# A transformer layer on eight cores rewritten: transposed data flow, projections between attention steps, ternary weights made in SBUF

### What is the reference?

```python
def _quantize(w):
    gamma = jnp.mean(jnp.abs(w))
    return jnp.clip(jnp.round(w / (gamma + 1e-8)), -1.0, 1.0)
def _bitlinear(x, w):
    return jnp.matmul(x, _quantize(w).T)

xn = _layernorm(x)
q, k, v = (xn @ w.T + b for each of wq, wk, wv), split into 32 heads
q, k = apply_rope(q), apply_rope(k)
scores = jnp.where(causal, q @ k.T / 8, -inf)
s = (softmax(scores) @ v) @ wo_w.T + wo_b
hidden = sigmoid(_bitlinear(xn, w1)) * _bitlinear(xn, w2)
g = _silu(_bitlinear(hidden, w3))
return x + s * g
```

### What was edited?

The program is new. The host lays the weights out in tiles of the transposed form and gives x also transposed; the result comes back transposed. Layer norm is followed at once by the projections of v (8 heads) and of q and k (2 heads). Attention then runs in 640 steps of one key tile for a pair of heads, two steps to a round; after each round a generator gives TensorE up to 10 matmuls (8 in the last quarter) of the next pair's q and k or of the next group's v. Scores of the two heads use rows 0 to 63 and 64 to 127 of the array, context and row sums use pieces of 32 columns. Diagonal tiles are computed only where they are not masked. The output projection is run beside the summing of |w3|. In the up-projection tiles of w1 and w2 are loaded in f32 and quantized in SBUF by three VectorE instructions; w3 is quantized beside it and goes through HBM in bf16. All 2048 columns of the sequence are done with one load of each weight; the intermediate of the first 512 columns stays in SBUF, the rest is stored and loaded again, and lies in SBUF whole through the down-projection.

```diff
+    def norms(p, xi, t_sq4):
+        b = pick()
+        for j in range(4):
+            t = mm(ps_p[b][32 * j:32 * j + 32, :], IND[:, :], SQ[xi * 4 + j][:, :], True, True,
+                   [t_sq4[j], t_pfree[b], t_ind], inc=(j == 3))
...
+    def qk_block(p, xi, tb, sqs):
+        b = pick()
...
+        for dt in range(DT):
+            t = mm(ps_p[b][:, :], WQK[p % 2][:, xi * 2048 + dt * 128:xi * 2048 + (dt + 1) * 128],
+                   XNT[:, dt * L + tb * 512:dt * L + (tb + 1) * 512], dt == 0, dt == DT - 1,
+                   w if dt == 0 else (), inc=(dt == DT - 1))
+            if dt < DT - 1:
+                yield
...
+    def scores(g):
+        p, qb, kt = steps[g]
+        c0 = max(0, kt - 4 * qb) * 128
+        for h in range(2):
+            hs = slice(64 * h, 64 * h + 64)
+            ts.append(mm(ps_s[g % 2][h][:, c0:512], ROT[p % 2][1][hs, kt * 128:(kt + 1) * 128],
+                         ROT[p % 2][0][hs, qb * 512 + c0:(qb + 1) * 512], True, True,
+                         [t_e.get((g - 2, h)), t_rope[(p, 0, qb)], t_rope[(p, 1, kt // 4)]], inc=True))
...
+        for h in range(2):
+            ex = EXP[g % 4][h]
+            t_e[(g, h)] = act(lambda e, h=h, ex=ex: e.activation(
+                ex[:, c0:512], ps_s[g % 2][h][:, c0:512], AF.Exp, bias=NEG[p % 2][:, h:h + 1],
+                scale=0.125), [ts[h], t_neg[p], t_ctxp.get(g - 4)])
+            if kt >= 4 * qb:
+                t_m[(g, h)] = po(lambda e, ex=ex: e.tensor_tensor(
+                    ex[:, c0:c0 + 128], ex[:, c0:c0 + 128], UT[:, :], ALU.mult),
+                    [t_e[(g, h)], t_ut])
...
+    def context(g):
...
+        for h in range(2):
+            for q in range(2):
+                col = kt * 512 + (p % 4) * 128 + 64 * h + 32 * q
+                mm(ps_c[64 * h + 32 * q:64 * h + 32 * q + 32, c0:512], vb[:, col:col + 32],
+                   EXP[g % 4][h][:, c0:512], kt == 0, last,
+                   [t_m[(g, h)], t_v[(p // 4, kt)], t_cfree[0]])
...
+        for i, (h, q, lo) in enumerate(jobs):
+            t = mm(ps_u[64 * h + 32 * q:64 * h + 32 * q + 32, lo - 256 * q:256], ONB[:, :],
+                   EXP[g % 4][h][:, lo:256 * q + 256], kt == 0,
+                   kt == 4 * qb + (1 if q == 0 else 3), [t_ufree[0], t_onb], inc=(i == len(jobs) - 1))
...
+        if last:
+            tr = dve(lambda e: e.reciprocal(REC[i][:, :], ps_u[:, 0:256]), [t, t_rec_free[i]])
+            tc = dve(lambda e: e.tensor_copy(RAW[i][:, :], ps_c[:, :]), [t, t_raw_free[i]])
+            t_ufree[0] = tr
+            t_cfree[0] = tc
...
+        rate = 10 if gv < 4 else 8
+        for m in range(20):
+            run_due()
+            scores(g)
+            scores(g + 1)
+            for k in prev:
+                context(k)
+            prev = [g, g + 1]
+            g += 2
+            fill(rate)
+            if m % 2 == 0 or p % 4 == 3:
+                gamma_red()
+                gamma_load()
...
+    def g3_load():
+        i = g3["load"]
+        if i < 88:
+            t_g3l[i] = dma("po", f"g3{i % 2}", G3[i % 2][:, :],
+                           bass.AP(w3_in, i * 131072, [[1024, 128], [1, 1024]]),
+                           [t_g3r.get(i - 2), t_last_ctx])
...
+    for n, (mo, tb) in enumerate(order):
+        drain_gen(o_block(mo, tb))
+        for _ in range(2):
+            g3_red()
+            g3_load()
...
+    def ternary(out, src, wi, waits):
+        a = dve(lambda e: e.tensor_scalar(out, src, INV[:, wi:wi + 1], 192.0, ALU.mult, ALU.add),
+                waits)
+        c = dve(lambda e: e.tensor_scalar(out, out, 191.0, 193.0, ALU.max, ALU.min), [a])
+        c = dve(lambda e: e.tensor_scalar(out, out, 192.0, None, ALU.subtract), [c])
...
+    for ht in range(HT):
+        for tb in range(TB):
+            for wi in range(2):
+                b = (2 * u + wi) % 8
+                for dt in range(DT):
+                    t = mm(banks[b][:, :], WB[(2 * ht + wi) % 4][:, dt * 128:(dt + 1) * 128],
+                           XNT[:, dt * L + tb * 512:dt * L + (tb + 1) * 512], dt == 0, dt == DT - 1,
+                           [t_wb[2 * ht + wi], t_bfree[b]] if dt == 0 else (), inc=(dt == DT - 1))
...
+            if tb == 0:
+                w_quant(2 * ht + 2)
+                w_load(2 * ht + 5)
...
+    units = [(m, tb) for tb in range(TB) for m in range(2)] + [
+        (m, tb) for m in range(2, MT) for tb in range(TB)]
...
+    for v, (m, tb) in enumerate(units):
+        for ht in range(HT):
+            w = []
+            if ht == 0:
+                w = [t_w3[m], t_bfree[b], t_up_dve]
+            if tb > 0 and ht % 11 == 0:
+                w = w + [t_hid[(tb, ht // 11)]]
+            t = mm(banks[b][:, :], W3[m % 2][:, ht * 128:(ht + 1) * 128],
+                   HID[tb][:, ht * 512:(ht + 1) * 512], ht == 0, ht == HT - 1, w, inc=(ht == HT - 1))
```

More of the change, by code:

```diff
@@ L12 @@
 AX = mybir.AxisListType
[L13 to L33, removed]
+L = 2048
+D = 2048
+H = 5632
+NP = 16
+DT = 16
+HT = 44
+MT = 16
+TB = 4
+LT = 16
+ENGS = ("sy", "act", "pe", "dve", "po")
 class Prog:
@@ L60, in tok @@
[L60 to L109, removed]
+        for s in ("pe", "act", "dve", "po"):
+            self._sem(s)
+    def _sem(self, name):
+        if name not in self.sems:
+            self.sems[name] = self._es.enter_context(self.nc.semaphore("S_" + name))
+            self.cnt[name] = 0
@@ new lines, in emit, with dma @@
+    def emit(self, eng, fn, waits=(), inc=True):
+        ws = [w for w in waits if w is not None and w[1] > 0]
+        if inc:
+            self.cnt[eng] += 1
+        self.items[eng].append((ws, fn, self.sems[eng] if inc else None, 1))
+        return (eng, self.cnt[eng])
+    def dma(self, eng, slot, out, in_, waits=()):
+        self._sem(slot)
+        ws = [w for w in waits if w is not None and w[1] > 0]
+        self.cnt[slot] += 16
+        self.items[eng].append((ws, lambda e: e.dma_start(out=out, in_=in_), self.sems[slot], 16))
+        return (slot, self.cnt[slot])
@@ L1148, in build_nc @@
-    if pend_ost[0] is not None:
-        po_, pou, pxb = pend_ost[0]
-        t_od = P.dma("sw", po_, oub[pxb][:, :], waits=[pou])
-        t_oub_free[pxb] = t_od
-        pend_ost[0] = None
-    P.emit("po", lambda e: e.nop(), waits=P.qtok("sw") + P.qtok("sq"))
-    with nc.allow_low_precision(reason="bf16 transposes and bf16 staging by design"), \
+    pe = lambda fn, waits=(), inc=True: P.emit("pe", fn, waits, inc)
+    act = lambda fn, waits=(): P.emit("act", fn, waits)
+    dve = lambda fn, waits=(): P.emit("dve", fn, waits)
@@ new lines, in build_nc, with at @@
+    po = lambda fn, waits=(): P.emit("po", fn, waits)
+    dma = P.dma
+    base = (nc.sbuf_base + 63) // 64 * 64
+    def at(name, off, cols, dt, rows=128):
+        return nc.alloc_sbuf_tensor_at(name, [rows, cols], dt, offset=base + off)
+    O_VB0, O_VB1, O_WV, O_WQK, O_G = 0, 16384, 32768, 49152, 65536
+    O_XNT = 90112
+    O_T, O_ROT, O_SST = 155648, 157696, 174080
+    O_EXP, O_CTX, O_GAM, O_SM = 176128, 184320, 196608, 204800
+    assert base + O_SM + 8000 <= nc.sbuf_top, (base, nc.sbuf_top)
@@ new lines, in build_nc, with small @@
+    REC = [at(f"REC{i}", O_CTX + 8192 + 1024 * i, 256, F32) for i in range(2)]
+    CO = [at(f"CO{i}", O_CTX + 10240 + 1024 * i, 512, BF16) for i in range(2)]
+    GAM = [at(f"GAM{i}", O_GAM + 4096 * i, 1024, F32) for i in range(2)]
+    o = O_SM
+    sm = {}
+    def small(name, cols, dt, sz):
+        nonlocal o
+        sm[name] = at(name, o, cols, dt)
+        o += (cols * sz + 31) // 32 * 32
+        return sm[name]
+    ID = small("ID", 128, BF16, 2)
+    UT = small("UT", 128, BF16, 2)
+    IND = small("IND", 32, BF16, 2)
@@ new lines, in build_nc @@
+    ONB = small("ONB", 32, BF16, 2)
+    ONF = small("ONF", 128, F32, 4)
+    BQK = small("BQK", 32, F32, 4)
+    BV = small("BV", 16, F32, 4)
+    BO = small("BO", 16, F32, 4)
+    GACC = small("GACC", 264, F32, 4)
+    GSM = small("GSM", 8, F32, 4)
+    INV = small("INV", 4, F32, 4)
+    NM = [small(f"NM{i}", 2, F32, 4) for i in range(2)]
+    NB = small("NB", 256, F32, 4)
+    MX = small("MX", 4, F32, 4)
+    NWT = small("NWT", 8, F32, 4)
+    NEG = [small(f"NEG{i}", 2, F32, 4) for i in range(2)]
@@ new lines, in build_nc, with mm @@
+    ps_p = [es.enter_context(nc.psum_tensor(f"pP{i}", [128, 512], F32)) for i in range(2)]
+    es_t = contextlib.ExitStack()
+    ps_t = [es_t.enter_context(nc.psum_tensor(f"pT{i}", [128, 1024], BF16)) for i in range(2)]
+    es_t.close()
+    ps_c = es.enter_context(nc.psum_tensor("pC", [128, 512], F32))
+    ps_u = es.enter_context(nc.psum_tensor("pU", [128, 512], F32))
+    def mm(out, lhsT, rhs, start, stop, waits=(), inc=False, skip=False):
+        return pe(lambda e: e.matmul(out, lhsT, rhs, start=start, stop=stop,
+                                     skip_group_check=skip), waits, inc)
@@ new lines, in build_nc, with load_x @@
+    t_id = dma("sy", "c_id", ID[:, :], id_in.ap())
+    t_wv = {}
+    XS = 3
+    t_x = {}
```

(282 more changed lines are left out.)

1450 lines of the change are left out of this document (412 added, 1038 removed).

### Where does the old version spend its time?

One profiled execution on the slowest core, in us unless ns is written; L12 is line 12 of the kernel. 1 busy time (PEld: TensorE's weight loads), 2 busy tenths in 40 slices (PEclk: granted clock), 3 DMA queues, 4 the chain that ended last, 5 costly groups with the idle time before them and its releaser, 6 DMA issues.

```text
span 7982.4 us, 51660 instructions; the slowest of 8 cores (7919.5 to 7982.4 us)
## 1 busy us (share of the span) xinstructions
PE 4275.8 (54%) x15760; PEld 1493.9 (19%) x15760; DVE 2566.0 (32%) x3595; ACT 1369.6 (17%) x1656; POOL 896.4 (11%) x1440
## 2 busy tenths in 40 slices
PE   0011114564553434356222325766989987799966
PEld 0000001221221000001000000111434433344433
DVE  0145545554322444444133333443112211122111
ACT  0000001222101333233122223333001100011000
POOL 0000002443201010111100001100000001100011
PEclk9855556787776555555555555555999998899988
DMA  9755564334323232368622225500232223322232
GB/s 110 126 178 169 169 164 138 84 82 103 88 72 96 71 93 76 92 166 193 159 92 72 77 74 128 136 18 17 60 108 74 74 78 103 102 77 74 78 111 80
DMA packets 738448, 811.41 MB, mean 102 GB/s; under 512 B 507904, under 2 KB 577920, under 8 KB 735104
## 3 DMA queue, kind: packets, MB, share of 16 engines
q0 software_dynamic: 93376, 360.79, 17.3%
q1 hardware_dynamic: 596416, 300.49, 16.0%
q10 hardware_dynamic: 48384, 146.82, 6.1%
HBM read 533.23 MB, written 222.30 MB: 95 GB/s over the span
## 4 chain that ended last, share of the span: by engine, by line
PE 41%; DMA 25%; DVE 18%; issue 6%; SPq 4%; ACT 3%; another core or an unknown queue 1%; POOL 1%; DVEq 0%; ACTq 0%; POOLq 0%
PE p L1093 8%; DMA gch<-w 8%; PE p L1024 8%; PE p L1036 7%; PE psc L846 6%; PE psS L806 4%; DVE rcs L852 4%; SPq L97 4%; DMA w3ch<-w 4%; PE pqkv L486 3%; DMA w1q<-q2c 3%; PE ps L922 3%; DVE q2c L434 3%; DMA w2q<-q2c 2%; DVE gacc L263 2%
## 5 line engine op out<-in xcount | busy, mean ns | idle before, releaser
L846 PE MATMUL psc<-expb,VBUF 128*65 128x512 bf16 x1280 | 675.3, 630 | 915.2 <-DVE expb L824 589.9
L814 ACT ACTIVATE expb<-psS,negm 128x1024 bf16<-128x1024 f32 x640 | 708.5, 1113 | 1181.1 <-PE psS L806 1181.1
L486 PE MATMUL pqkv<-wXT,XNT 128*128 128x512 bf16 x3072 | 760.9, 405 | 110.3 <-ACT qe L498 93.9
L1093 PE MATMUL p<-w3b,HIDT 128*128 128x512 bf16 x2816 | 624.6, 386 | 214.8 <-DMA w3b<-w3qT 214.8
L1024 PE MATMUL p<-XNT,w12b 128*128 128x512 bf16 x2816 | 640.6, 381 | 61.0 <-issue 36.1
L806 PE MATMUL psS<-qtb,ktb 64*128 64x512 bf16 x1280 | 659.2, 617 | 15.1 <-DMA ktb<-k_sc 15.1
L1036 PE MATMUL p<-XNT,w12b 128*128 128x512 bf16 x2816 | 636.5, 379 | 2.1 <-DMA w12b<-w2qT 2.0
L321 PE MATMUL pstr<-id_sb,xcb 128*128 128x128 bf16 x256 | 29.8, 309 | 1018.8 <-DVE xcb L308 1018.8
L852 DVE RECIPROCAL rcs<-psc 1x512 bf16<-1x512 f32 x128 | 429.4, 3355 | 269.1 <-PE psc L846 268.1
L263 DVE TENSOR_REDUCE gacc<-gch 128x1 f32<-128x1024 f32 (+1 forms) x272 | 322.5, 1188 | 460.6 <-DMA gch<-w 459.9
L854 PE MATMUL psbc<-rcs,ones 1*64 1x512 bf16 x128 | 76.9, 601 | 720.3 <-DVE rcs L852 720.3
(11 more groups left out here) (107 smaller groups left out, 3092.5 us busy)
## 6 DMA issues: line engine op xcount, KB each, us to landing
gch<-w ACTq DMA_DIRECT2D x256, 512.0 KB, 4.6
dch<-w POOLq DMA_DIRECT2D x176, 512.0 KB, 4.5
w3ch<-w POOLq DMA_DIRECT2D x64, 704.0 KB, 5.4
w3b<-w3qT SPq DMA_DIRECT2D x16, 2816.0 KB, 18.1
w1q<-q2c POOLq DMA_DIRECT2D x88, 256.0 KB, 2.4
w2q<-q2c POOLq DMA_DIRECT2D x88, 256.0 KB, 2.3
w1qT<-rpb POOLq DMA_DIRECT2D x32, 704.0 KB, 5.9
w2qT<-rpb POOLq DMA_DIRECT2D x32, 704.0 KB, 6.6
```

The costliest lines, as they stand in the source:

```text
L486: P.emit("pe", (lambda pp, dtt, ltt, wbb: lambda e: e.matmul(pp[:, :], XNT[:, dtt * L + ltt * 128:dtt * L + ltt * 128 + 128], wXT[wbb][:, ...
L814: t_exp = P.emit("act", (lambda ps_, ex_, gl, nn: lambda e: e.activation(ex_[:, 0:gl * 512], ps_[:, 0:gl * 512], AF.Exp, bias=negm[:, nn:n ...
L846: t_cm = P.emit("pe", (lambda vs, ex_, jj, st, sp: lambda e: e.matmul(psc[:, :], vs, ex_[:, jj * 512:(jj + 1) * 512], start=st, stop=sp))( ...
L1093: lambda e: e.matmul(pp[:, l4 * 512:(l4 + 1) * 512], HIDT[:, ht_ * 1024 + ltl_ * 128: ht_ * 1024 + ltl_ * 128 + 128], w3b[hh][:, hl * 512: ...
```

### How fast was the old version?

| what | value |
|---|---|
| time, median of 2 runs | 8000.03 us (7962.82 to 8037.24) |
| profiled execution | span 7982.4 us on core 2, the slowest (the time of that execution is not listed apart from the two above) |
| spans of the 8 cores | 7919.5 to 7982.4 us, mean granted clock 0.702 to 0.705 |
| busy | PE 4275.8 us (54%), DVE 2566.0, ACT 1369.6, POOL 896.4 |
| chain that ended last | PE 41%, DMA 25%, DVE 18%, issue 6% |
| HBM | 533.23 MB read, 222.30 MB written |

### What was predicted before the run?

TensorE's work, nearly without idling at 2.4 GHz, was taken as the bound: start 200, attention 1,150, output projection 280, up 1,290, down 670, sum 3,590 us, stated as 3,640 us; range 3,400 to 4,200 us.

### Did it help?

The edit saved 50.3% of the run time.

The new program takes 3,981.3 us (2 runs, 3,980.96 to 3,981.68), 0.4971 of the time before (95% interval 0.491 to 0.5031). The forecast was 3,640 us, from 3,400 to 4,200.

What follows compares the result with a forecast made beforehand.

Steps and rivals of the forecast that it cites:

- Pieces on different rows or columns overlap: Attention: score, context and row-sum matmuls run at once, taking 310 us instead of 990; chance 0.75.
- single file: Attention: score, context and row-sum matmuls run one after another, 990 us instead of 310; whole kernel about 4,270 us.
- TensorE busy nearly throughout: Whole kernel: TensorE hardly idles and runs at its 2.4 GHz level, so the time is summed from its work.
- 230 us for drains, issue and pair ends: Attention: 230 us added to the matmul work, making the stage 1,150 us.
- Exp stays below: Attention: exp takes about 0.7 ms, less than the stage's 1,150 us.
- Output projection, 280 us: Output projection: 88 pieces of w3 need 255 us against 230 us of matmul; with wo, 280 us.
- Up 1,290, down 670: FFN: up-projection 1,277 us of matmul, put at 1,290; down-projection 625 us plus 45 us of reloading, 670.
- the 45 us for reloading the intermediate: Down-projection: 45 us for loading the intermediate again, on top of 625 us.
- 14 at the start: Start: normalization, 384 matmuls and 256 transposes, paced by loads, estimated at 200 us.
- the sum of 3,590: Whole kernel: the stage times added up to 3,590 us; the forecast given was 3,640 us.

### Why was the prediction right, and where its sum was off?

**The main cause of the halving.** Projections and attention together fell from 5,555 to 1,735 us, 3,820 of the 4,003 us by which the two profiled spans differ; the rest is the FFN (249 us less, in whose down-projection the old TensorE waited 215 us for w3) and the output projection (66 us more). Two things share the 3,820 us nearly evenly, if they are taken out in this order. One is the preparation of the FFN weights: with the sums, quantization and repacking taken out of the old kernel its attention ended at 3,365 instead of 5,555 us, 2,190 us earlier, with TensorE's work unchanged. TensorE had waited for VectorE, for bias loads issued by GpSimd and for ScalarE, all of which did the preparation as well; which part of it did the harm was not tried. In the new kernel what of it stands beside attention, the sums, costs 176 us there (and 18 us in the start); quantization has moved into the up-projection, where TensorE is busy 1,216 of 1,218 us all the same. That is a gain of about 2,000 us (2,190 less 194). The other, 1,820 us, is the structure: 3,365 us without the preparation in the old kernel, 1,541 in the new. In the old attention without the preparation TensorE was busy 1,332 of 1,930 us at clock 0.50, its 1.2 GHz level, and waited 496 us for the division; the new one runs projections in its gaps, at a mean clock of 0.88. Of this part two pieces were measured: with the projections taken out of the rounds attention took 338 us longer, with all score, context and row-sum matmuls put on the same rows or columns 286 us longer. How the rest divides among the clock, the early start and the division was not tried.

The forecast built the new time up from TensorE's work and did not need this split; it named the waits and the clock of the old attention, but not the preparation. It also read these waits wrong: in the 600 us of old attention that it read TensorE did not wait for exp in every step, but 144 us for the division at 37 block ends, 28 us for the copy of the context behind it, and not for exp at all.

**"Pieces on different rows or columns overlap" (given 0.75): right.** The pieces are the score, context and row-sum matmuls, which use 64 rows or 32 columns of the array. Four 32-column pieces took 0.40 us, and 1.04 us when put on the same columns. The Trainium skill's page "TensorEngine Tiling (Array Packing)", Key Properties, says that such tiles work in parallel; this trace agrees. The forecast of 680 us more work in single file measured 553 us, of which 286 us reached the end of the stage. That the single-file kernel took 4,269 us, as the forecast of about 4,270 us for that case, is chance: it is 3,981 + 288, and not 3,590 + 680.

**"TensorE busy nearly throughout" attention and "230 us for drains, issue and pair ends": the step that failed.** The stage was put at 1,150 us (610 of projections, 310 of pieces, 230 for the rest) and took 1,549. The missing term, 400 us, is idle time. 262 us of it are waits for VectorE, which is busy for only 701 us; but its copies out of PSUM stand in program order behind instructions that wait for DMAs, and these DMAs go through one SyncE queue, which itself waited 264 us for stores of reciprocals to land. By the medians over the eight cores the stage took 1,539 us, without the reciprocals' trip through HBM 1,341 us, without the sums of |w| 1,358 us, and without both 1,275 us. The two hide part of one another's waits; without both, TensorE's waits for VectorE fall from 262 to 60 us, and 183 us of idle time are left, of which exp is the largest single wait (60 us). The forecast had no term for what VectorE waits for.

That TensorE's own busy time came to 1,149 us, just the 1,150 forecast, is luck. The projections took 674 us instead of 610, at a mean clock of 0.88, norms and a few early matmuls of the output projection 43 us, and the pieces about 430 us instead of 310. In a full round at clock 1.00, 3.57 us long, the ten projection matmuls at 0.216 us leave 1.41 us for the pieces, where the forecast's prices give 1.14. So the 230 us went into dearer work; how much of the extra 0.27 us per round is drains was not measured. (Of the 2,560 row sums in the forecast 2,304 were run; side by side the others would be about 6 us.)

**Exp stays below: right,** 691 us of ScalarE's time, forecast as 0.7 ms; TensorE waited 47 us for it.

**Output projection, 280 us: too small.** It took 375 us, and 223 us without the sums of |w3|, so the sums and not the matmuls set it, as forecast. But the 88 pieces of w3 took 320 us, 3.6 us each instead of 2.9, and then came another 52 us of matmuls. Loading (4.7 us) and reducing (1.2 us) a piece were priced rightly; what was left out is that copies out of PSUM and reductions share VectorE and hold one another up: TensorE waited 120 us for these copies.

**Up 1,290, down 670: 1,218 and 652 us.** The 0.227 us of a matmul was the busy time of one group of the old up-projection divided by its number. Two groups take turns there, and where the last matmul of one overlaps the first of the next the time counts in both. The engine as a whole was busy 486.22 us for 2,240 matmuls in that stage, 0.217 us each, and the new up-projection takes 1,218/5,632 = 0.216 us. In the down-projection the 45 us for reloading the intermediate were an estimate that no row of before gave; TensorE idled 40 us there, 37 of them for w3 and none for the intermediate.

So about +400 in attention and +95 in the output projection, less 72 and 18 in the FFN and 14 at the start, make the 391 us between the sum of 3,590 and the measured 3,981.

### What carries over to other kernels?

Work put "beside" a stage is not free. Here preparing the FFN weights beside the old projections and attention held TensorE for 2,190 us, on engines and queues that also served the stage, while quantization beside the new up-projection left it busy for 1,216 of 1,218 us. When a stage is budgeted by TensorE's work, list the instructions of each other engine's queue that wait for a DMA: here 25 MB of reciprocals sent to HBM and back, ahead of copies out of PSUM, cost attention about as much (198 us) as 92 MB of weights loaded and summed (181 us). Price an optimization by taking it out: letting pieces of matmuls overlap saved 553 us of TensorE's work but 286 us of time.

### What did the runs show of the hardware beyond what was expected?

Four matmuls with 32 columns took 0.40 us side by side on different columns, about the 0.38 us that one takes from start to end, and 1.04 us on the same columns. Four scores took 0.61 us with two on each half of the rows, and 1.03 us on one half.

Small transfers of the new kernel were slow to land: median 7.0 us for 1 KB of norms written to HBM, 5.4 us for reciprocals read back, 3.6 us for the swap of 32 KB within SBUF. The traffic of the sums is not the whole reason. The swap took 1.9 us with the reciprocals' trip alone taken out and the sums still loading (116 GB/s in the stage), and 2.8 us with the sums alone taken out (69 GB/s); the norms still took 5.8 us with both out (54 GB/s). What sets these times was not tried further.

```profile
QS<-QE SPq DMA_DIRECT2D x512, 32.0 KB, 3.6
RB<-rec_sc SPq DMA_DIRECT2D x128, 128.0 KB, 5.4
...
nrm_sc<-NM SPq DMA_DIRECT2D x16, 1.0 KB, 7.0
```

The Trainium skill's page "DMA: Bandwidth & Descriptors", in its section on the anatomy of one DMA on the GpSimd path, puts the fixed part of a DMA at about 2.0 us, most of it the receipt of the last write. The 1 KB bias loads of the old kernel, which GpSimd issues, agree in four of five groups (medians 1.9 to 2.2 us; the fifth 6.3 us); the transfers above are issued by SyncE, for which that section gives no figure.

Where TensorE waited more it was also granted less. The same matmuls of the new attention kept it busy for 1,109 us at a mean clock of 0.94 (without the sums and the trip), 1,149 us at 0.88 (as it is) and 1,267 us at 0.80 (projections apart).

The old attention without the preparation kept TensorE busy 69% of the time (1,332 of 1,930 us), in stretches of up to 14.8 us without a gap over 0.15 us, and was still granted 0.50 throughout; the new up-projection, busy all the time on all eight cores, was granted 1.00 for 1,218 us. What decides between the two was not tried.
